# Patch matmuls inside the setup, a re-ordered drain and fill, and unrolled experts two at a time

## The diff under test

The patch phase disappears as a phase. Its 16 blocks are put between the setup's matmuls on TensorE, and their token writes between the setup's steps on VectorE. The first three big loads go out on ScalarE's queue, the others on SyncE's; the zeroing of the expert buffer and one weight load move to ScalarE's queue behind the fourth block. At the end of the token phase the last pair's attention output is computed among the router work of the pair before, in the PSUM of the scores, and GpSimd sends half of the rows of pair 30 one step earlier. The expert phase is unrolled with four load buffers: two experts at a time share TensorE by halves of its columns (gate and up) or rows (down), ScalarE applies Silu and VectorE one product over 128 partitions, both engines share the copies, the next round's transposes go ahead of the down products, and each partition holds two neighbouring slots, so that rows move in pieces of 1 KB. At the start of the layer phase GpSimd computes the first `rstd` after three gathers of pair 2, not after eight, and has an order of its own for the first pass.

```diff
                 sp.dma_start(dst, src, allow_slow_non_contiguous=True).then_inc(ld, 16)
-            sp.dma_start(m.wtok[:, :, :], d["wtok"]).then_inc(m.wtok_loaded, 16)
-            for n in range(2):
-                sp.sem_inc(m.patches_loaded[n], 16)
-                sp.dma_start(m.pat[n][:, :, :], d["xpat"][n]).then_inc(m.patches_loaded[n], 16)
...
+            for i in range(2, 2 * GROUPS):
+                sp.wait_ge(mm[i % 2], i // 2)
+                sp.dma_start(pat[i % 2][:, :, :], d["xpat"][i]).then_inc(loaded[i % 2], 16)
...
+            act.dma_start(wtok[:, :, :], d["wtok"]).then_inc(wl, 16)
+            for n in range(2):
+                act.dma_start(pat[n][:, :, :], d["xpat"][n]).then_inc(loaded[n], 16)
...
+            act.wait_ge(zz, 1)
+            act.wait_ge(mm[1], 2)
+            act.dma_start(m.wd[:, :, :, :], d["wd"]).then_inc(wdl, 16)
+            for n in range(SLOTS1 // 2048):
+                act.dma_start(d["buf1"][2048 * n:2048 * n + 2048, :].rearrange("(p a) c -> p (a c)", p=128),
...
+            act.wait_ge(kern_ready, 1)
+            act.dma_start(d["kpad"][0:1, SEQ:SEQ + SEQP], krow[:, :]).then_inc(kst, 16)
+            act.wait_ge(kst, 32)
+            for a in range(2):
+                src = bass.AP(tensor=d["kpad"].tensor, offset=ROWS * (1 - a), ap=[[1, ROWS], [1, SEQP]])
+                act.dma_start(hank[:, a, :], src).then_inc(hk, 16)
...
+        BLOCK_AFTER = {0: 10, 2: 11, 4: 12, 6: 13, 7: 14}
...
+            def patches(i):
+                n = i % 2
+                pe.wait_ge(loaded[n], 16 * (i // 2) + 16)
+                if i >= 2:
+                    pe.wait_ge(tok_ready[n], i // 2)
+                for k in range(KCH):
+                    last = T.matmul(tps[n][:, :], lhsT=wtok[:, k, :], rhs=pat[n][:, k, :],
+                                    start=(k == 0), stop=(k == KCH - 1))
+                last.then_inc(mm[n], 1)
+            pe.wait_ge(wl, 16)
+            patches(0)
+            patches(1)
             pe.wait_ge(ld, 16 * len(loads))
...
+            patches(7)
             pe.wait_ge(rank2_ready, 1)
...
+            patches(8)
             pe.wait_ge(a_ready, 1)
...
+            patches(9)
             pe.wait_ge(v0_ready, 1)
...
+                if k in BLOCK_AFTER:
+                    patches(BLOCK_AFTER[k])
             pe.wait_ge(power_ready, len(doublings))
             T.matmul(ps[2][0:1, 0:SEQP], lhsT=bc[:, 1:2], rhs=vm[:, 0:SEQP], start=True, stop=True).then_inc(kern_mm, 1)
+            patches(15)
             pe.wait_ge(hk, 32)
...
+            def tokens(i):
+                n = i % 2
+                dve.wait_ge(mm[n], i // 2 + 1)
+                V.scalar_tensor_tensor(
+                    out=m.tok[:, NT * i:NT * i + NT].rearrange("p (b t) -> p b t", b=GB // 2),
+                    in0=tps[n][:, :].rearrange("p (b t) -> p b t", b=GB // 2),
+                    scalar=m.tokb[:, 0:1], in1=pos, op0=ALU.add, op1=ALU.mult).then_inc(tok_ready[n], 1)
...
                 if ahead:
                     patches(r + 2)
+                if not front:
+                    send_rows(r - 2, xf2[p], sli2[p], scattered[p], range(TILES))
                 if back:
                     rstd2(r - 1)
+                if not front:
+                    send_rows(r - 2, xf2[p], sli2[p], scattered[p], range(TILES, 2 * TILES))
                 if ahead:
...
             normed2(last - 1, xf2[(last - 1) % 2])
+            heads_back(last, osb2[last % 2], at)
             router(last - 1)
+            heads_normed(last, at)
             gate_up(last - 1)
             shared_out(last - 1)
+            attention_out(last, at)
             positions(last - 1)
             pe.wait_ge(hres_ready, last)
             pe.wait_ge(pos_read, last)
-            heads_back(last, osb2[last % 2])
-            heads_normed(last)
-            attention_out(last)
             normed2(last, xf2[last % 2])
             router(last)
             gate_up(last)
...
-            routed(PAIRS - 1)
-            step = Steps(dve, own_b, STEPS_B * PAIRS)
-            heads_normed(step, PAIRS)
-            residual(step, PAIRS)
-            statistics2(step, PAIRS)
-            routed(PAIRS)
+            last = PAIRS
+            back_step = Steps(dve, own_b, STEPS_B * last)
+            step = Steps(dve, own_c, STEPS_C * (last - 1))
+            normed2(last - 1, xf2[(last - 1) % 2], scattered[(last - 1) % 2], (last - 2) // 2)
+            heads_normed(back_step, last, at)
+            best(step, last - 1)
+            hidden(step, last - 1)
+            chosen(step, last - 1)
+            shared_out(step, last - 1)
+            residual(back_step, last, at)
+            statistics2(back_step, last)
+            slots(step, last - 1, sli2[(last - 1) % 2], scattered[(last - 1) % 2], (last - 2) // 2)
+            normed2(last, xf2[last % 2], scattered[last % 2], (last - 1) // 2)
+            weights(step, last - 1)
+            step = Steps(dve, own_c, STEPS_C * last)
+            best(step, last)
+            chosen(step, last)
+            hidden(step, last)
+            slots(step, last, sli2[last % 2], scattered[last % 2], (last - 1) // 2)
+            shared_out(step, last)
+            weights(step, last)
...
+        rows = [sb(f"x_rows{p}", [128, WAYS, 2, HID]) for p in range(BUFS)]
+        w13 = [sb(f"x_w13_{p}", [128, WAYS, 2 * EH]) for p in range(BUFS)]
+        w2 = [sb(f"x_w2_{p}", [2 * EH, 2, HID]) for p in range(BUFS)]
         ys = [sb(f"x_out{p}", [128, WAYS, 2, HID]) for p in two]
...
+        def slots_of(t, r):
+            return t[WAYS * CAP * r:WAYS * CAP * r + WAYS * CAP, :].rearrange("(n p a) c -> p n a c", n=WAYS, p=128)
...
+            for r in range(N):
+                p = r % BUFS
+                if r >= BUFS:
+                    sp.wait_ge(y_mm, r - BUFS + 1)
+                sp.dma_start(rows[p][:, :, :, :], slots_of(d["buf1"], r)).then_inc(loaded[p], 16)
+                sp.dma_start(w13[p][:, :, :], d["w13"][WAYS * r:WAYS * r + WAYS, :, :].rearrange("n k c -> k n c")
                              ).then_inc(loaded[p], 16)
+                sp.dma_start(w2[p][:, :, :], d["w2"][WAYS * r:WAYS * r + WAYS, :, :].rearrange("(q x) k c -> (x k) q c", x=2)
                              ).then_inc(loaded[p], 16)
...
+            def turn(r):
+                p = r % BUFS
+                pe.wait_ge(loaded[p], 48 * (r // BUFS) + 48)
+                if r >= 1:
+                    pe.wait_ge(xa_ready, r)
+                    pe.wait_ge(xd_ready, r)
+                for q in two:
+                    for x in two:
+                        for a in two:
+                            last = T.transpose(tps[q][:, x, 128 * a:128 * a + 128], rows[p][:, 2 * q + x, a, :], ident)
+                    last.then_inc(t_mm, 1)
+            def gate_up(r):
+                for q in two:
+                    pe.wait_ge((xa_ready, xd_ready)[q], r + 1)
+                    if r >= 1:
+                        pe.wait_ge(h_ready, 2 * r + q - 1)
+                    for k in two:
+                        for x in two:
+                            last = T.matmul(gps[q][EH * x:EH * x + EH, k, :],
+                                            lhsT=w13[r % BUFS][:, 2 * q + x, EH * k:EH * k + EH], rhs=xT[q][:, x, :],
+                                            start=True, stop=True, tile_position=(0, EH * x))
+                    last.then_inc(gu_mm, 1)
+            def down(r):
+                if r >= 2:
+                    pe.wait_ge(ya_ready, r - 1)
+                    pe.wait_ge(yd_ready, r - 1)
+                for q in two:
+                    pe.wait_ge(h_ready, 2 * r + q + 1)
+                    for a in two:
+                        for x in two:
+                            k = slice(EH * x, EH * x + EH)
+                            last = T.matmul(yps[r % 2][x][:, q, a, :], lhsT=hh[q][k, 128 * a:128 * a + 128],
+                                            rhs=w2[r % BUFS][k, q, :], start=True, stop=True, tile_position=(EH * x, 0))
+                last.then_inc(y_mm, 1)
+            turn(0)
+            for r in range(N):
+                gate_up(r)
+                if r + 1 < N:
+                    turn(r + 1)
+                down(r)
...
+                    A.activation(sg[q][:, :], gps[q][:, 0, :], ACT.Silu).then_inc(sg_ready, 1)
...
+                    V.tensor_tensor(hh[q][:, :], sg[q][:, :], gps[q][:, 1, :], ALU.mult).then_inc(h_ready, 1)
...
                     rstd2(r)
-            for f in (1, 2):
-                indices(f, f % 2)
-                for n in range(NK):
-                    gather(f % 2, n)
-            rstd(1)
-            passes(pool, body)
+            def first_body():
+                pool.wait_ge(comb, 2)
+                indices(3, 1)
+                for e in range(E2):
+                    if e == 1:
+                        rstd2(1)
+                    if e == 4:
+                        rstd(2)
+                    gather(1, e)
```

(129 more changed lines are left out.)

104 lines of the change are left out of this document (34 added, 70 removed).

## The computation

```python
def _L0_tok_ref(X, W, b, class_token, pos_embed):
    ...
    tokens = jnp.einsum('bpi,hi->bph', patches, W) + b      # 2352 values per patch -> 128
    tokens = jnp.concatenate([cls, tokens], axis=1)
    return tokens * pos_embed[None, :, :]

def _L0_ffn_ref(x, gate_w, w1, w3, w2, sw1, sw3, sw2):
    ...
    pos = jnp.take_along_axis(jnp.cumsum(oh, axis=0), flat_e[:, None], axis=1)[:, 0] - 1
    buf = jnp.zeros((E, CAP, d), dtype=xf.dtype).at[flat_e, pos].set(x_pairs, mode='drop')
    h = jax.nn.silu(jnp.einsum('ecd,edh->ech', buf, w1)) * jnp.einsum('ecd,edh->ech', buf, w3)
    y = jnp.einsum('ech,ehd->ecd', h, w2)                   # 64 experts, 256 rows, hidden size 64
    ...
    return (shared + routed).reshape(bs, slen, d)

    h = concatenate(tokens, text)
    h = h + _L0_attn_ref(_layernorm(h), ...)
    h = h + _L0_ffn_ref(_layernorm(h), ...)
    h = h + _L1_attn_ref(_layernorm(h), ...)    # state-space layer: a 193-tap kernel made from its parameters
    h = h + _L1_ffn_ref(_layernorm(h), ...)     # 8 experts, hidden size 256
    return h
```

## Where the time went without the edit

| what | value |
|---|---|
| time, median of 3 runs | 2951.18 us (2950.0 to 2953.58) |
| time of the profiled execution, and its span | 2948.1 us, 2945.8 us |
| TensorE, VectorE, ScalarE, GpSimd busy over the span | 90%, 63%, 44%, 54% |
| 0 to 100 us (setup): TensorE busy, clock, DMA share, GB/s | 30.42 us, 1.00, 0.46, 176 |
| 160 to 200 us (patches): the same | 37.33 us, 1.00, 0.70, 263 |
| 1,520 to 1,540 us (end of the token phase): the same | 4.25 us, 0.50, 0.10, 7 |
| 1,560 to 1,570 us (first experts): the same | 10.00 us, 0.73, 0.69, 255 |
| 1,600 to 1,640 us (experts): the same | 36.19 us, 1.00, 0.66, 190 |
| 1,680 to 1,690 us (end of the experts): the same | 3.04 us, 0.74, 0.19, 54 |
| 1,770 to 1,780 us (fill of the layer phase): the same | 2.58 us, 0.50, 0.40, 137 |
| loads of patch blocks, issue to landing (median) | 8.9 us |
| transposes of expert rows, all 16 rounds, TensorE busy | 18.3 us |

### Its profile

One profiled execution on the slowest core, in us unless ns is written; L12 is line 12 of the kernel. 1 busy time (PEld: TensorE's weight loads), 2 busy tenths in 40 slices (PEclk: granted clock), 3 DMA queues, 4 the chain that ended last, 5 costly groups with the idle time before them and its releaser, 6 DMA issues. The chain is left out here.

```text
span 2945.8 us, 46619 instructions
## 1 busy us (share of the span) xinstructions
PE 2657.6 (90%) x14510; PEld 1720.4 (58%) x14510; DVE 1858.8 (63%) x5343; ACT 1304.2 (44%) x3076; POOL 1603.7 (54%) x1004
## 2 busy tenths in 40 slices
PE   2796999999999999999947728999999999999998
PEld 2684566666666666666625515555555555555565
DVE  4001156666666666666643347888888888888862
ACT  0001467777777777777614413333333333333332
POOL 0001025555555555555560088777777777777721
PEclk9996599999999999999958958999999999999999
DMA  6471000000000000000006512222222222222210
GB/s 237 150 283 50 3 8 17 16 16 15 14 13 12 11 10 9 8 8 6 5 5 189 155 21 61 65 64 63 63 67 64 64 61 61 61 61 61 61 50 30
DMA packets 191473, 163.12 MB, mean 55 GB/s; under 512 B 114486, under 2 KB 178823, under 8 KB 183866
## 3 DMA queue, kind: packets, MB, share of 16 engines
q1 hardware_dynamic: 60090, 130.94, 12.6%
q0 software_dynamic: 114688, 23.11, 5.6%
q10 hardware_dynamic: 16640, 8.39, 0.9%
HBM read 128.46 MB, written 36.28 MB: 56 GB/s over the span
## 5 line engine op out<-in xcount | busy, mean ns | idle before, releaser
L676 POOL DMA_INDIRECT scratch_buf<-xf,slot_i x256 | 563.4, 2201 | 75.3 <-issue 75.3
L1572 POOL DMA_INDIRECT s_gathered<-scratch_y,s_slots x256 | 566.0, 2211 | 54.3 <-issue 51.5
L1779 ACT ACTIVATE s_silu<-s_gate_ps 128x388 f32<-128x388 f32 x512 | 252.3, 493 | 668.0 <-PE s_gate_ps L1680 665.6
L1149 DVE TENSOR_REDUCE minus_maxima<-scores 97x4 f32<-97x772 f32 x256 | 246.1, 961 | 323.7 <-PE scores L770 316.7
L1685 PE MATMUL s_up_ps<-s_x_expert,tok 128*128 128x388 f32 x1024 | 418.7, 491 | 10.8 <-POOL s_x_expert L1581 10.8
L1680 PE MATMUL s_gate_ps<-s_xgT,tok 128*128 128x388 f32 x1024 | 427.8, 499 | 0.6
L1948 DVE TENSOR_TENSOR s_hidden<-s_silu,s_up_ps 128x388 f32<-128x388 f32 x512 | 286.1, 563 | 218.1 <-PE s_up_ps L1685 204.0
L1693 PE MATMUL s_moe_ps<-s_hidden,wd 128*128 128x388 f32 x1024 | 417.9, 490 | 0.0
L1000 ACT ACTIVATE probs_rows<-scores,minus_maxima 97x193 f32<-97x193 f32 x1024 | 345.7, 427 | 48.8 <-DVE minus_maxima L1149 48.8
L1007 ACT ACTIVATE probs<-scores 97x776 f32<-97x776 f32 x256 | 209.2, 817 | 239.0 <-PE scores L783 238.1
L1581 POOL TENSOR_TENSOR s_x_expert<-s_xgT,s_w_all 128x388 f32<-128x388 f32 x256 | 261.2, 1022 | 82.1 <-PE s_up_ps L1685 51.6
(11 more groups left out here) (322 smaller groups left out, 4005.3 us busy)
## 6 DMA issues: line engine op xcount, KB each, us to landing
s_w_all<-scratch_buf SPq DMA_DIRECT2D x32, 1552.0 KB, 6.2
patches<-in_xpat SPq DMA_DIRECT2D x16, 2432.0 KB, 8.9
scratch_buf<-zrow SPq DMA_DIRECT2D x8, 1024.0 KB, 27.1
x_rows<-scratch_buf SPq DMA_DIRECT2D x16, 512.0 KB, 4.4
scratch_y<-x_out ACTq DMA_DIRECT2D x16, 512.0 KB, 6.3
scratch_buf<-xf,slot_i POOLq DMA_INDIRECT x256, 5.2
x_w<-in_w SPq DMA_DIRECT2D x16, 256.0 KB, 6.3
s_gathered<-scratch_y,s_slots POOLq DMA_INDIRECT x256, 6.5
```

What stands on the lines that cost most here:

```text
L676: nc.gpsimd.indirect_dma_start(out=d["buf1"], out_offset=bass.IndirectOffsetOnAxis(ap=sli[:, n:n + 1], axis=0), in_=xf[:, n % TILES, :], i ...
L1572: nc.gpsimd.indirect_dma_start(out=ga2[p][:, n, :], out_offset=None, in_=d["y1"], in_offset=bass.IndirectOffsetOnAxis(ap=sl2[p][:, n:n + 1 ...
L1779: A.activation(sg[k % 2][:, :], g_ps[k % 2][:, 0:COLS], ACT.Silu).then_inc(sg_ready, 1)
```

## Expected

The prediction took the change to act at four places where the whole core waits for one thing; gains of 70, 32, 7 and 4 us sum to 113 us, giving a forecast of 2840 us, between 2810 and 2880.

## On the chip

The edit saved 3.2% of the run time.

The changed kernel takes 2860.06 us (median of 4 runs, 2846.46 to 2861.21) against 2952.38 us: a ratio of 0.9677, with a 95% interval of 0.9647 to 0.9707. The profiled execution took 2861.21 us, with a span of 2859.3 us, 86.5 us under the span before (the profiled execution before was 2 to 6 us shorter than the timed ones, so the medians lie 92.3 us apart).

The account below looks back on a forecast made before the run.

Parts of the forecast that it names:

- The setup: Setup and patches, run one after the other before: merged, they were to take 171 us in place of 241, gaining 70 us.
- the pace: Merged setup: after a first block near 23 us, fifteen more patch blocks at about 9.6 us each.
- The experts: Expert phase: overlapping products on parts of TensorE's array were to bring about 126 us to 94 us, gaining 32 us.
- the waiting: Expert phase: some waiting beside 57 us of gate-up and down and 18.3 us of transposes, 94 us in all.
- The end of the token phase: GpSimd waits 8.02 us there before sending 16 transfers; an earlier attention output was to save perhaps 7 us.
- low clock: Strongest slower case: the drain's 0.50 clock lasts through the experts, whose waits leave TensorE idle, 24 us lost; slower 0.03.
- The fill of the layer phase: Start of the layer phase: earlier `rstd` gives pair 1 a lead, pair 2's still follows the gathers; gain 4 us.

## Review

### Why the prediction was right in its sum and wrong in its terms

The forecast was 2840 us (2810 to 2880) from four gains of 70, 32, 7 and 4 us. The kernel took 2860 us, a ratio of 0.9677. The main cause is two stretches: setup and patches together became 54.9 us shorter, the expert phase 53.1 us. With the old setup and patch phase put back alone, the changed kernel took 2905.86 us, some 56 us more by the ratios. The new setup alone in the kernel before shortened the profiled execution by 56.8 us, but the median of six runs by only 31: four of them had a lower mean clock (0.938 to 0.939, against 0.949). With both experts of a pair put on one half of TensorE's array (the second expert's results are then left out), the expert phase went from 83.8 to 123.3 us.

1. **The setup gained 55 us, not 70.** The step was: first block near 23 us, fifteen more at 9.6 us, a tail of 4. Start and tail were near; the pace was mis-sized. Fourteen blocks measured 10.6 us each. I had read the 8.86 us a block of before as the pace of the loads through two buffers (8.9 us each), and added 0.7 us. But TensorE's own products filled 8.46 us of it (135.3 / 16), and its waits for blocks came to 7.7 us in all. In the new setup they fill 8.97 us (143.5 / 16), at a clock of 0.91 to 0.92 from 20 to 80 us and 0.83 from 80 to 100, where it was 1.00 before. Waits for blocks add 9.0 us in all, and setup's small products and the waits of their chain take the rest. Room in the DMA queues would not have saved the forecast: with the zeroing sent piece by piece, the DMA share from 60 to 110 us fell from 1.01 to 0.85, and the setup ended at 183.9 us, within the 183.2 to 185.5 us of five kernels that zero in one burst. "DMA: Bandwidth & Descriptors" in the Trainium skill, section "Issuing engines are not separate DMA queues", says that issuing from several engines saves only the sequencer's issue time. The trace agrees: with two queues in use the share stayed at 1.01, and a 1 MB piece of zeros took 32.4 us from issue to landing (median), against 27.1 on one queue before.

2. **The experts gained 53 us, not 32.** The mechanism was right and its size too small. I took 0.6 of the busy time of gate-up and down, 57 us, and 18.3 us of transposes; of the 94 us that I expected this leaves 19 for waiting. Gate-up measured 31.7 of 60.5 us (0.52) and down 18.8 of 34.2 us (0.55), with the single product as long as before (390 ns). On one half of the array the same products take 60.0 and 32.9 us, so the second half is worth 39.5 us of phase. "TensorEngine Tiling (Array Packing)" in the Trainium skill, section "Theoretical Speedup", gives up to 2x for a dimension of 64 or less. The trace agrees: 60.0 / 31.7 = 1.89 and 32.9 / 18.8 = 1.75. The term that was mis-sized most is the waiting: from TensorE's first transpose of the phase to its last product are 68.3 us, and gate-up, down and transposes (18.4 us) add up to 68.9, so next to none is left. The 13.6 us that stay won on one half belong to all else that changed in the phase (four buffers, larger pieces, copies shared by two engines, Silu, the order of the transposes); what each of those is worth was not tried. TensorE's 6.5 us of waiting for ScalarE's copies of turned rows are among them: they are 0.0 with the new phase on one half. From 1,520 to 1,570 us DMA showed a share of 1.09 at 363 GB/s with TensorE busy 47.90 of the 50 us, against 0.64 at 188 GB/s before: by that count the transfers have no room left either.

3. **The end of the token phase gained nothing.** The step was that an earlier attention output saves perhaps 7 us, and by itself it does: from GpSimd's last `rstd` of the phase but one to the end of its last row transfer the time fell from 68.9 to 59.4 us, and to 59.1 to 60.6 us in the five other kernels with the new order of that end. With the new setup and the old order it was 67.5 us. But the profiled token phase was 6.8 us longer, since TensorE ran 40 us of its last pass at half clock. I had placed low clock only where TensorE waits. With the new order the token phase took 1294.8 to 1300.0 us in three other kernels, where the clock fell for some 3 us, 1308.4 us in one with two falls of some 10 us, and 1311.9 us in one where it stayed low for 40 us as here; the change's own runs of 2846 and 2860 us lie about as far apart, but only one of the longer ones has a trace.

4. **The fill of the layer phase lost 14.5 us in place of gaining 4.** The step was that an earlier first `rstd` gives pair 1 a lead, while pair 2's still follows the gathers. I did not follow what else GpSimd would do in order. Its new program asks for pair 1's second `rstd` after the first gather of pair 3; before the change this stood behind all of pair 3's gathers. VectorE takes pair 2's gathered rows into its sums between two steps of pair 1, so that value needs pair 2's last gather whatever pair 1 does: it was ready 60.0 us after the first gather, and before the change 60.2 us after it. The earlier first `rstd` thus brought nothing, and GpSimd stood 14.55 us with seven gathers undone, on which the first expert rows depend. VectorE's timeline of the changed kernel shows the stop between pair 1's steps; the last two lines are the first gather and that value in the kernel before:

```profile
1620.64 0.62 DVE L1910 SCALAR_TENSOR_TENSOR s_y<-s_conv_ps,s_norm_w,s_bias_conv 128x388 f32<-128x388 f32 x1 [2.57 <-PE s_conv_ps L1660]
1632.64 1.14 DVE L1884 SCALAR_TENSOR_TENSOR s_h<-s_gathered,s_wts,hres 97x128 f32<-97x128 f32 x4 [11.38 <-DMA s_gathered<-scratch_y,s_slots]
...
1645.38 0.17 DVE L1940 TENSOR_SCALAR s_var<-s_meanvar 97x4 f32<-97x4 f32 x1
...
1686.56 2.21 POOL L1572 DMA_INDIRECT s_gathered<-scratch_y,s_slots  x1 [1.03 <-issue]
...
1746.71 0.17 DVE L1898 TENSOR_SCALAR s_var<-s_meanvar 97x4 f32<-97x4 f32 x1
```

With that one `rstd` moved behind the gathers, the stretch took 93.6 us in place of 104.3. It is 3.8 us longer than before even so, and 3.54 us of it are a wait of GpSimd for the first `rstd` of pair 2.

The terms that were too small and too large nearly cancel: +21.1 us for the experts against -15.1, -13.8 and -18.5 us for setup, token phase and fill and 0.2 us of the rest leave 86.5 us of the sum of 113. So the sum held in part by luck: with the 32 us that were forecast for the experts the kernel would have taken some 2881 us (an estimate, 2860 + 21), just outside the range.

What stays open is what makes the clock fall in a busy stretch and what sets how long it stays low. It was seen with the old and the new setup, and with the old and the new order at the end of the token phase, for about 3, 10 and 40 us.

### What to carry to other kernels

Products that use half of the array's columns or rows are worth pairing on its two halves: look at the busy time of the group, not at the length of one product, to see whether they overlap. An early start on an engine that works in order pays only if the next engine's order lets the work pass; ask what that engine does between the two steps, and never put a wait for it ahead of transfers that don't need it. A long stream of loads and products can take in a chain that mostly waits, but price the merged stretch by the busy time of all that one engine then does. A pace that is close to the time of a load needn't be set by the load: look first at how long the engine was busy and what it waited for.

### What the runs showed of the hardware that was not expected

TensorE's granted clock fell to half (1.2 of 2.4 GHz) near the end of the token phase, before the pipeline runs empty, in the profiled execution of the changed kernel and of all six kernels tried beside it, and not in that of the kernel before. In the changed kernel TensorE was busy 18.43 of the 20 us at whose end it fell (from 1,380 to 1,400 us); the last gaps were 0.99 and 0.58 us. It stayed at half for 40 us with TensorE busy throughout, and about as long in one other kernel, while in the five others it came back after 3 to 10 us. Two products that follow each other on the same half of the array did not keep the other half idle: in that order gate-up's busy time was 33.7 us, in part at a lower clock, against 31.7 in alternation and 60.0 with one half alone.
